# Weighted values with tokens on partitions, and the side projections between the two pairs moved ahead of both

### What does this kernel compute?

```python
def _attn(q, k, v, mask):                      # 8 heads of 64
    scores = jnp.einsum('bhid,bhjd->bhij', qh, kh) * SCALE
    scores = jnp.where(mask[:, None] > 0, scores, -jnp.inf)
    w = jax.nn.softmax(scores, axis=-1)
    out = jnp.einsum('bhij,bhjd->bhid', w, vh)
    return out.transpose(0, 2, 1, 3).reshape(Bq, Nt, D)
...
edge_features = _ln(_attn(eq, nk, nv, n2e_mask) + pe, norm1_g, norm1_b)
node_features = _ln(pe + _attn(nq, ek, ev, incidence_matrix), norm2_g, norm2_b)
h = jax.nn.gelu(_lin(node_features, ffn_w1, ffn_b1), approximate=False)
out = _ln(node_features + _lin(h, ffn_w2, ffn_b2), norm3_g, norm3_b)
```

### What was edited?

The product that weighs the values swaps its operands: the transposed probabilities are now the stationary matrix (128 rows, 128 columns) and the 64 value columns of a head are the moving one, for each block of 128 tokens on its own. The result has tokens on partitions, so the copy to `heads_t` and the transposes behind it are dropped, and `head_rows` reads the product directly. The lists of side pieces have two places in a quad instead of three: what stood between the two pairs now stands ahead of both.

```diff
 SIDE_PIECES = [
-    ([(2, 0), (2, 1), (3, 0)], [(3, 1), (4, 0)], [(4, 1)]),
-    ([(5, 0), (5, 1), (6, 0)], [(6, 1), (7, 0), (7, 1)], []),
+    ([(2, 0), (2, 1), (3, 0)], [(3, 1), (4, 0), (4, 1)]),
+    ([(5, 0), (5, 1), (6, 0)], [(6, 1), (7, 0), (7, 1)]),
 ]
-SIDE_SPLITS = [([2], [3], [4]), ([5], [6, 7], [])]
+SIDE_SPLITS = [([2], [3, 4]), ([5], [6, 7])]
...
     def head_rows(self, dve, h, p):
-        pair = h.pos * PAIRS + p
         dve.wait_ge(self.s_inv, h.pos * QUADS + p // 2 + 1)
-        dve.wait_ge(self.s_rows_ps, pair + 1)
+        dve.wait_ge(self.s_pv, h.head0 + 2 * p + 2)
...
             def weigh_values(h, p):
...
                 at_least(pe_eng, s_rows, h.pos * PAIRS + p - 1)
-
-                pe_eng.wait_ge(s_probs_out, h.head0 + 2 * p + 2)
-                for j in range(NT):
-                    for a in range(2):
-                        u = 2 * p + a
-                        last = mm(heads_ps[p % 2][a * HD:(a + 1) * HD, 0:N], v_rows[h.slot][:, j, u * HD:(u + 1) * HD],
-                                  probs_t[:, u % QUAD, j, :], start=j == 0, stop=j == NT - 1)
-                last.then_inc(s_pv, 2)
+                for a in range(2):
+                    u = 2 * p + a
+                    pe_eng.wait_ge(s_probs_out, h.head0 + u + 1)
+                    for t in range(NT):
+                        out = heads_ps[p % 2][:, t * P + a * HD:t * P + (a + 1) * HD]
+                        for j in range(NT):
+                            last = mm(out, probs_t[:, u % QUAD, j, t * P:(t + 1) * P],
+                                      v_rows[h.slot][:, j, u * HD:(u + 1) * HD], start=j == 0, stop=j == NT - 1)
+                    last.then_inc(s_pv, 1)
...
                     for own in range(2):
                         transpose_probs(h, q, own)
-                        if q or h.before is not None:
-                            late.transpose_heads_halves(pe_eng, h if q else h.before, (2 * q - 2) % PAIRS, own)
                     side_pieces(h, q, 1)
...
                     weigh_values(h, 2 * q)
-                    side_pieces(h, q, 2)
                     weigh_values(h, 2 * q + 1)
...
             def half(h):
                 for q in range(QUADS):
-                    if q == 0 and h.before is not None:
-                        late.heads_out(act, h.before, PAIRS - 1)
-                    elif q:
-                        late.heads_out(act, h, 2 * q - 1)
...
-                    late.heads_out(act, h, 2 * q)
-                    side_splits(h, q, 2)
```

More of the change, by code:

```diff
@@ L39 @@
 SIDE_PIECES = [
-    ([(2, 0), (2, 1), (3, 0)], [(3, 1), (4, 0)], [(4, 1)]),
-    ([(5, 0), (5, 1), (6, 0)], [(6, 1), (7, 0), (7, 1)], []),
-]
-SIDE_SPLITS = [([2], [3], [4]), ([5], [6, 7], [])]
-SECOND_PIECES = [([(2, 0), (2, 1), (3, 0)], [(3, 1)], []), ([], [], [])]
-SECOND_SPLITS = [([2], [3], []), ([], [], [])]
+    ([(2, 0), (2, 1), (3, 0)], [(3, 1), (4, 0), (4, 1)]),
+    ([(5, 0), (5, 1), (6, 0)], [(6, 1), (7, 0), (7, 1)]),
+]
+SIDE_SPLITS = [([2], [3, 4]), ([5], [6, 7])]
+SECOND_PIECES = [([(2, 0), (2, 1), (3, 0)], [(3, 1)]), ([], [])]
+SECOND_SPLITS = [([2], [3]), ([], [])]
 FIRST_EDGES_PIECES = [(j, c) for j in (0, 1, 4, 5, 6, 7) for c in range(2)]
 FIRST_EDGES_SPLITS = [0, 1, 4, 5, 6, 7]
[L51 to L54, removed]
+END_PIECES = [([(2, 0), (2, 1), (3, 0)], [(3, 1)]), ([], [(0, 0), (0, 1), (1, 0), (1, 1)])]
+END_SPLITS = [([2], [3]), ([], [0, 1])]
+LAST_PIECES = [([(6, 1), (7, 0), (7, 1)], []), ([], [])]
+LAST_SPLITS = [([6, 7], []), ([], [])]
 BETWEEN_PIECES, BETWEEN_SPLITS = [(4, 0), (4, 1), (5, 0), (5, 1), (6, 0)], [4, 5]
@@ L275, in __init__ @@
                    for i, n in enumerate(("q2_hi", "q2_lo", "k2_hi", "k2_lo"))]
-        self.heads_t = [sb(f"heads_t{i}", [P, N]) for i in range(2)]
         self.ident = sb("ident", [P, P])
@@ L288, in __init__ @@
         self.s_pv = sem("values_weighted")
-        self.s_heads_t = sem("heads_t_ready")
-        self.s_first_heads, self.s_rows_ps = sem("first_heads_transposed"), sem("rows_transposed")
         self.s_rows = sem("rows_ready")
@@ L305, in __init__ @@
         self.s_passed = {"sp": sem("rows_passed_sp"), "dve": sem("rows_passed_dve")}
-    def heads_out(self, act, h, p):
-        pair = h.pos * PAIRS + p
[L310 to L331, removed]
-            for a in range(2):
[L333 to L339, removed]
     def head_rows(self, dve, h, p):
-        pair = h.pos * PAIRS + p
         dve.wait_ge(self.s_inv, h.pos * QUADS + p // 2 + 1)
-        dve.wait_ge(self.s_rows_ps, pair + 1)
+        dve.wait_ge(self.s_pv, h.head0 + 2 * p + 2)
         dve.tensor_tensor(self.rows[h.slot][:, p, :].rearrange("p (t a d) -> p t a d", t=NT, a=2),
@@ L1585, in do_pass @@
                     hidden(r, f)
-                    if isinstance(r, int) and r == 0 and f == 1:
-                        late.transpose_heads(pe_eng, last_rows, PAIRS - 2)
-                        late.transpose_heads(pe_eng, last_rows, PAIRS - 1)
                     if f:
@@ L1603, in setup @@
             def setup():
-                late.heads_out(act, last_rows, PAIRS - 1)
+                pass
             def do_pass(r, par, i, last=False):
```

### What does the profiler show before the change?

The page is one execution under the profiler, slowest core; times in us unless marked ns, Lnnn a source line. Parts: engine busy times, 40 slices in busy tenths (PEclk is TensorE's granted clock), DMA queues, the critical chain, the costliest instruction groups (busy, mean ns, idle before and its releaser), DMA issues. The chain is left out here.

```text
span 3257.2 us, 64550 instructions
## 1 busy us (share of the span) xinstructions
PE 3206.2 (98%) x24140; PEld 2688.6 (83%) x24140; DVE 1681.6 (52%) x4599; ACT 1410.5 (43%) x3885; POOL 1484.4 (46%) x1130
## 2 busy tenths in 40 slices
PE   8999999999999999999999799999999999999998
PEld 7788888888888888888888688888888888888886
DVE  4555555555555555555555454444444444444444
ACT  5666666666666666666666521111111111111111
POOL 1455555555656555555555333333333333222234
PEclk9999999999999999999999899999999999999999
DMA  3223233332333232332322421111111111111110
GB/s 130 60 75 76 76 75 76 76 82 72 76 82 76 76 77 75 78 76 73 82 73 76 119 86 52 52 52 52 52 52 52 52 52 49 29 40 44 46 52 26
DMA packets 521794, 217.68 MB, mean 67 GB/s; under 512 B 385472, under 2 KB 465344, under 8 KB 521536
## 3 DMA queue, kind: packets, MB, share of 16 engines
q1 hardware_dynamic: 521536, 214.24, 24.9%
HBM read 148.14 MB, written 66.06 MB: 66 GB/s over the span
## 5 line engine op out<-in xcount | busy, mean ns | idle before, releaser
L831 PE MATMUL proj_ps<-matrices 128*128 128x256 f32 (+1 forms) x2560 | 814.0, 318 | 8.1 <-DVE matrices L1158 4.1
L832 PE MATMUL proj_ps<-matrices 128*128 128x256 f32 (+1 forms) x2560 | 779.7, 305 | 0.0
L833 PE MATMUL proj_ps<-matrices 128*128 128x256 f32 (+1 forms) x2560 | 779.6, 305 | 0.0
L1612 ACT ACTIVATE hid<-hid_ps,b_c 128x512 f32<-128x512 f32 x256 | 176.6, 690 | 1156.5 <-PE hid_ps L1555 1156.5
L1046 ACT ACTIVATE probs<-quad_ps,neg_max 128x256 f32<-128x256 f32 x1024 | 468.7, 483 | 197.1 <-DVE neg_max L1181 197.1
L831 PEld LDWEIGHTS proj_ps<-matrices 128*128 128x128 f32 x2560 | 487.6, 190 | 74.4 <-issue 33.9
L1653 DVE CAST hid_hi<-hid 128x512 fp32r<-128x512 f32 x256 | 157.0, 613 | 721.0 <-ACT hid L1612 721.0
L833 PEld LDWEIGHTS proj_ps<-matrices 128*128 128x128 f32 x2560 | 487.9, 191 | 22.2
L832 PEld LDWEIGHTS proj_ps<-matrices 128*128 128x128 f32 x2560 | 488.4, 191 | 16.3
L1181 DVE CUSTOM_DVE_ANT_0 quad_ps<-quad_ps,mask 128x256 f32<-128x256 f32 x1024 | 397.5, 460 | 200.2 <-PE quad_ps L900 187.1
L1553 PE MATMUL hid_ps<-z_t_hi,matrices 128*128 128x512 f32 x1024 | 399.3, 390 | 6.0 <-PEq L414 5.3
(11 more groups left out here) (128 smaller groups left out, 5348.7 us busy)
## 6 DMA issues: line engine op xcount, KB each, us to landing
pe<-x SPq DMA_DIRECT2D x32, 512.0 KB, 3.5
pe_rows<-pe SPq DMA_DIRECT2D x32, 512.0 KB, 2.8
pe_again<-pe_rows SPq DMA_DIRECT2D x32, 512.0 KB, 4.0
node_rows<-rows SPq DMA_DIRECT2D x64, 256.0 KB, 2.9
z_blocks<-node_rows SPq DMA_DIRECT2D x64, 256.0 KB, 4.3
z<-node_rows SPq DMA_DIRECT2D x16, 1024.0 KB, 6.8
xr<-x SPq DMA_DIRECT2D x16, 1024.0 KB, 8.2
out<-xr SPq DMA_DIRECT2D x64, 256.0 KB, 2.0
```

Source lines behind the costliest of these rows:

```text
L831: mm(out, stat_hi, mov_hi, start=first, stop=False)
L832: mm(out, stat_hi, mov_lo, start=False, stop=False)
L833: return mm(out, stat_lo, mov_hi, start=False, stop=last)
```

### What were the times without the change?

| what | value |
|---|---|
| time, median of 3 runs | 3260.27 us (3259.15 to 3261.02) |
| time of the profiled execution | 3259.02 us |
| span of the profiled execution | 3257.2 us |
| TensorE busy | 3206.2 us (98%) |
| weight loads busy | 2688.6 us (83%) |
| VectorE busy | 1681.6 us (52%) |
| ScalarE busy | 1410.5 us (43%) |
| GpSimd busy | 1484.4 us (46%) |
| granted TensorE clock, mean | 0.994 |
| TensorE busy in the stretch 60 to 1842.8 us | 1765.19 of 1782.80 us |

### What happened to the run time?

Run time went up by 4.7%.

| | before | after |
|---|---|---|
| time, median | 3259.71 us (3258.7 to 3261.02) | 3413.26 us (3407.8 to 3415.78) |
| ratio, 95% interval | | 1.0469 [1.0454, 1.0485] |
| span of the profiled execution | 3257.2 us | 3412.0 us |
| TensorE busy | 3206.2 us (98%) | 3371.5 us (99%) |
| weight loads busy | 2688.6 us (83%) | 3001.8 us (88%) |

What follows compares the result with a forecast made beforehand. The prediction took TensorE to bound the attention part. Weighting +225 us, head transposes -33, gathered side pieces -10 and waits -5 summed to +177 us: 3437 us, range 3405 to 3475 us, chance of slower 0.92.

Steps and rivals of the forecast that it cites:

- What bounds the kernel: Attention part: TensorE, busy 1765 of 1783 us, sets the time; copies taken off ScalarE shorten nothing by themselves.
- the loads set the pace: Weighting after the swap: 16 records a pair, each at its float32 128 by 128 load's 0.113 us, hiding 64 columns.
- switching between projections and weighting: Step into the weighting: about 0.08 us added to each pair after the swap, making 1.89 us against 1.01 before.
- The gathering of the side pieces: First quad of each half: one change between float32r and float32 and back saved, 0.16 to 0.2 us, about 10 us.
- The head transposes: Attention part: 254 blocks of four head transposes removed, 0.13 us each, saving 33 us.
- The waits: TensorE's waits for probabilities and for `rows`: small before, more cover after, perhaps 5 us less.
- The prediction's strongest case for it: Weighting: short columns behind loads go at 0.065 us a record, 1.04 us for 16; about 3225 us; chance of faster 0.06.

### Why was the prediction right, and which terms of it were off?

**What bounds the kernel.** The prediction said that TensorE bounds the attention part, so that what it must issue moves the end. That held: the change in its blocks, in its transposes and in its waits sums to +156 us beside 154.8 us between the spans, and the sum needs no term for the 99 us of work less on ScalarE.

**The main cause: the loads set the pace.** The prediction said that each of 16 records of a pair would cost its weight load of 128 by 128 in float32, 0.113 us, with the 64 columns behind it. The trace after shows 32 records in 3.62 us, 0.113 us each, and two runs show that it is the load. This is the main cause of the slowdown: the weighting of two pairs of heads takes 3.62 us where it took 2.20 or 1.97 us, 196 us in all, and what the swap saves in transposes and waits is 40 us. With 128 moving columns instead of 64, and the same loads, the kernel took 3414.19 us, the same as the 3413.26 us of the change. With loads of 64 columns and the same number of records, and with VectorE's work so ordered that no new wait hid the gain, it took 3227.06 us, 186 us less; two pairs took 2.10 us in its trace. Both are single runs. Before the swap the same multiplications took 1.10 us a pair or less, where it is now 1.81, and the loads did not set the pace: the eight loads of 64 columns were done in 0.63 us, and the eight records of 256 moving columns, of two heads on different halves of the array, took 1.08 us. With the swap alone, the side pieces at their old places, the kernel took 3407.59 us (ratio 1.0455 [1.0437, 1.0472]), which is 147 us of the slowdown; the 6 us to the full change are within the spread of the runs.

The Trainium skill, in "TensorE: Matmul & The Clock Gate", section "LDWEIGHTS (loading the stationary operand)", gives a load as the number of its columns divided by 1.2, in ns. By that, as an estimate, 128 columns are 107 ns and 64 are 53 ns. The trace agrees to within 0.01 us: 0.113 us a record with 128 columns, and 1.94 us for 32 loads, 0.06 us each, with 64. The Trainium skill, in "TensorEngine Tiling (Array Packing)", section "When to Use Tiling", advises, where the moving side has at most 64 columns, to swap the operands and use column tiling. The kernel before stood in that form, and leaving it cost 147 us here in the run with the swap alone.

**The term that was off: switching between projections and weighting.** The prediction put a pair at 1.01 us before and at 1.89 us after, 0.88 us more and 225 us in all. Two things are off in it, and they add up. To 16 times 0.113 us it added 0.08 us of switching for each pair, 20 us in all, from the 0.21 us step between a projection and the old weighting. After the swap that step is 0.12 us, as between two projections, and 32 records with all their surroundings are 3.62 us, nothing above 32 times 0.113. And the 1.01 us of the old pair were counted from its own start, so that the same switching, which was real there, was left out: a pair took 1.10 us in a first quad, and 0.98 in a second. The mean rise is 0.77 us a pair. The weighting and the gathering together were put at 225 - 10 = 215 us and measured 196 us, some 11 us of it from the price after and 8 us from the price before. That is nearly the whole distance from the forecast +177 us to the measured +154 us.

**The gathering of the side pieces.** The prediction put it at -10 us, through one change between float32r and float32 saved in each half. In the old orientation the sign was right and the size near: with the pieces moved alone, and the moments of the rows left at their place on VectorE, the kernel took 3243.07 us (ratio 0.9949 [0.9932, 0.9965]), 16 us less than before. What is saved there goes with the shape of the loads and not with the type, as the last section shows. In the swapped kernel there was nothing left to save: with a piece between the pairs, the two weightings and the switch back to projections took 3.62 us, as the two do without a piece between them, and the full change is no faster than the swap alone (3413.26 against 3407.59 us). What the prediction didn't see is the risk in it. The same edit also moved a split in front of the moments of the rows on VectorE, and with the pieces moved alone the kernel took 3351.28 us, 91 us more than before: the moments came 2.7 us later after the rows, the blocks of the edges with them, and TensorE waited 82 us for exponentials instead of 13. In the measured change this cost stays hidden, its waits for exponentials being 7.8 us. The longer weighting gives the chain its time: with the loads halved and VectorE's order left as in the change, the waits were 81.3 us and the kernel took 3344.22 us, and with the moments early as well they were 10.4 us and it took 3227.06 us.

**Transposes and waits.** The head transposes were put at 33 us and measured 30 (0.24 us in each of 127 quads). The waits were put at 5 us less and came to 10: those for exponentials fell by 5.1 us (12.9 to 7.8), and 4.6 us more came from one wait at the start of the feed-forward part (5.3 to 0.7 us).

**The way to a faster kernel.** The prediction's strongest case for it was that short columns behind a load go at the pace of the transposes, 0.065 us a record, so that the weighting would cost no more than before. Behind loads of 128 by 128 the pace is 0.113 us; loads of 64 columns reached 0.063 us (2.01 us for 32).

### What carries over to other kernels?

Price a matmul by the larger of its load and its moving columns: turning operands so that a matrix of 128 by 128 is loaded for each 64 moving columns cost 0.113 us a record here, with 64 columns behind it or 128, and dropping a copy and a set of transposes worth 30 us did not pay for it. When lists of pieces are merged, look at every engine that follows the list: a split that moved ahead of the moments on VectorE was worth 108 us (3351 against 3243 us), though no instruction was added. And when a test makes a stage shorter, look for waits that the length of that stage had covered, before its time is read as a price.

### What did the runs show of the hardware that was not expected?

The step into a block with loads of another shape was longer, with a change of type or without one. Between float32r projections (loads of 128 by 128) and the float32 weighting, the step into loads of 64 columns was 0.21 us, in the old orientation and also in the swapped one with half loads. Into float32 loads of 128 by 128 it was 0.12 us, no more than between two projections. And from the float32r scores, with loads of 64 rows, into the float32r projections it was 0.21 us as well, with no change of type. The timeline of TensorE in the kernel before:

```profile
909.28 0.28 PE L900 MATMUL quad_ps<-k_hi,q_lo 64*128 64x256 f32 x2
909.49 0.39 PE L831 MATMUL proj_ps<-matrices 128*128 128x256 f32 x1
```

So a saved switch is to be looked for where the shape of the loads changes, rather than where float32r gives way to float32. What in the engine takes the time, no run here shows.

Short waits lowered the granted clock in some places. With the pieces moved alone, TensorE waited for exponentials 66 times, 3.6 us at the longest. Some stretches of 28 us of that kernel (length, busy time, granted clock, share of the DMA engines, GB/s):

```profile
906.00:934.00 28.00, 26.64 (x273) 1.00 0.31 78
934.00:962.00 28.00, 28.00 (x286) 1.00 0.29 74
962.00:990.00 28.00, 24.79 (x236) 0.94 0.28 67
...
1074.00:1102.00 28.00, 25.55 (x257) 0.88 0.30 63
```

The first stretch lost 1.4 us to a wait and kept the full clock; the two that lost 3.2 and 2.5 us have a mean between the two levels of 2.4 and 1.2 GHz. Over the profiled execution the clock was 0.985 beside 0.994 before. That lower mean is worth about 30 us in 3341.5, as an estimate, and together with the 69 us of added waits, less the 16 us that the gathering gains, it makes 83 us, beside 84 us between the spans (3341.5 and 3257.2 us). So a wait cost more than its own length.
